# The group rows of the second setup phase are fetched three behind each block instead of 17 at once, and the verdict on the counts is worked out ahead of layer 0's last loop

## The diff under test

In the second setup phase the 17 indirect fetches are issued three at a time behind the copies of blocks 2 to 7, and VectorE waits for those of its own search, by one semaphore for each of the five searches. In layer 0, the five steps that sum up the checks of the counts run at the end of the unrolled part, TensorE's sum over the partitions runs ahead of its `run` and goes to `unit_ps` instead of `post_ps`, and the 12 steps that write the control values run ahead of VectorE's `run`.

```diff
-        groups_in = nc.alloc_semaphore(name="groups_in")
...
+    groups_in = [sem(f"first_groups_in{i}") for i in range(len(SEARCHES))]
+    GROUPS_FROM, GROUPS_EACH = 2, 3
...
-                    if b == 2:
+                    if b == GROUPS_FROM:
                         pool.wait_ge(groups_found, 1)
+                    if b >= GROUPS_FROM:
                         of = dst[0:E // GE * GE].rearrange("(g e) -> g e", e=GE)
-                        for c in range(LIST_CH):
+                        begun = (b - GROUPS_FROM) * GROUPS_EACH
+                        for c in range(begun, min(begun + GROUPS_EACH, LIST_CH)):
                             nc.gpsimd.indirect_dma_start(
                                 group_rows[:, c, :], None, of,
-                                bass.IndirectOffsetOnAxis(ap=group_i[:, c:c + 1], axis=0)).then_inc(groups_in, 16)
+                                bass.IndirectOffsetOnAxis(ap=group_i[:, c:c + 1], axis=0)
+                            ).then_inc(groups_in[c // SEARCH], 16)
...
                 def search(of):
-                    if of[0] == 0:
-                        dve.wait_ge(groups_in, 16 * LIST_CH)
+                    dve.wait_ge(groups_in[of[0] // SEARCH], 16 * len(of))
...
+            cert_ps, cover_ps = unit_ps[0][:, 0:1], unit_ps[0][:, 1:2]
...
                     certify_to(len(STRIPS))
                     dve.wait_ge(certified, len(STRIPS))
+                    find_bad_counts()      # the five steps, moved
                     dve.wait_ge(acc_added, NG + 2)
                     for q in range(NG, LAST_STEP):
                         if q in parts_at:
                             node_parts(*parts_at[q])
+                    control_later()        # the 12 steps, moved; they read cert_ps and cover_ps
...
                 run(dve, DVE_ENGINE, edges, nodes, next_window)
-                if build:
-                    ...                    # the same 5 + 12 steps, on post_ps
...
-                run(pe, PE_ENGINE, edges, nodes)
                 if build:
                     pe.wait_ge(control_step, 5)
-                    nc.tensor.matmul(post_ps[:, 0:2], ones[:, :], found[:, :], start=True, stop=True
+                    pe.wait_ge(evacuated, len(UNITS))
+                    nc.tensor.matmul(unit_ps[0][:, 0:2], ones[:, :], found[:, :], start=True, stop=True
                                      ).then_inc(cert_summed, 1)
+                run(pe, PE_ENGINE, edges, nodes)
```

More of the change, by code:

```diff
@@ L665, in first_nodes @@
     first_row = env["first_row"]
-    groups_in, table_stored, lists_in = env["groups_in"], env["table_stored"], env["lists_in"]
+    table_stored, lists_in = env["table_stored"], env["lists_in"]
     SEARCH = 4
     SEARCHES = [range(c, min(c + SEARCH, LIST_CH)) for c in range(0, LIST_CH, SEARCH)]
+    groups_in = [sem(f"first_groups_in{i}") for i in range(len(SEARCHES))]
+    GROUPS_FROM, GROUPS_EACH = 2, 3
     FOUND_IN = 6 + len(SEARCHES)
@@ L1853, in nodes, with control_link, find_bad_counts, control_later @@
                     node_parts(range(PARTS), b, m)
+                steps_done = [0]
+                def control_link(ins):
+                    steps_done[0] += 1
+                    ins.then_inc(control_step, 1)
+                    dve.wait_ge(control_step, steps_done[0])
+                def find_bad_counts():
+                    control_link(nc.vector.tensor_reduce(found[:, 0:1], cert[:, :], AX.X, ALU.max))
+                    control_link(nc.vector.tensor_reduce(found[:, 1:2], direct[:, :], AX.X, ALU.max))
+                    control_link(nc.vector.tensor_tensor(found[:, 0:1], found[:, 0:1], found[:, 1:2], ALU.max))
+                    control_link(nc.vector.tensor_scalar(found[:, 0:1], found[:, 0:1], COUNT_MAX, None, ALU.is_ge))
+                    control_link(nc.vector.tensor_reduce(found[:, 1:2], cover[:, :], AX.X, ALU.add))
+                def control_later():
+                    dve.wait_ge(cert_summed, 1)
+                    later, later_masked = env["ordered"][1], env["masked"][1]
+                    control_link(nc.vector.tensor_scalar(later[:, :], cert_ps, 0.0, ordered[:, 0:1],
+                                                         ALU.is_equal, ALU.mult))
+                    control_link(nc.vector.scalar_tensor_tensor(out=later[:, :], in0=cover_ps,
+                                                                scalar=float(DENSE_EDGES), in1=later[:, :],
+                                                                op0=ALU.is_equal, op1=ALU.mult))
+                    control_link(nc.vector.tensor_scalar(keep[:, :], later[:, :], -1.0, None, ALU.mult))
+                    make_control(nc, control_link, env["control"][1], later, later_masked, last_f,
+                                 env["passes_f"], env["schedule"])
                 def next_window(p):
```

## What the kernel has to compute

```python
h = relu(layernorm(x)); x = x + L0(h)   # sum over edges of (h @ weight[type])[src], plus h @ loop_weight + bias
h = relu(layernorm(x)); x = x + L1(h)   # concat(h, segment_sum(h[src], dst)) @ W.T + b
h = relu(layernorm(x)); x = x + L2(h)   # edge MLP on (h[src], h[dst], edge_attr), mean over dst, plus h @ Wn + bn
h = relu(layernorm(x)); x = x + L3(h)   # sum over edges of (h[src], edge_attr) @ W1 + b1, then a linear layer
return x
```

## Baseline

| what | value |
|---|---|
| three runs | 5345.15, 5353.68, 5359.69 us |
| profiled execution, its own time | 5347.78 us |
| profiled execution, span | 5346.0 us |
| mean granted TensorE clock | 0.788 of full speed |
| busy share: TensorE, GpSimd, VectorE, ScalarE | 72%, 71%, 43%, 36% |
| DMA | 642.20 MB, mean 120 GB/s |

### Profiler output for the unedited kernel

The page is one execution under the profiler, slowest core; times in us unless marked ns, Lnnn a source line. Parts: engine busy times, 40 slices in busy tenths (PEclk is TensorE's granted clock), DMA queues, the critical chain, the costliest instruction groups (busy, mean ns, idle before and its releaser), DMA issues. The chain is left out here.

```text
span 5346.0 us, 72943 instructions
## 1 busy us (share of the span) xinstructions
PE 3836.6 (72%) x23943; PEld 2744.6 (51%) x23944; DVE 2295.6 (43%) x6093; ACT 1905.2 (36%) x3413; POOL 3820.9 (71%) x4018
## 2 busy tenths in 40 slices
PE   3847667666677776569986666766777776776997
PEld 2436556555444444335544555555565565653444
DVE  6669765555554454323333222323333333332121
ACT  3602444444555555301112333333333333430000
POOL 4177777777777777667755777777777777776776
PEclk7955555556665556589987999999989999988998
DMA  6712333333333333367752222323333333336774
GB/s 206 311 38 65 90 88 91 88 100 94 102 102 94 102 92 103 78 229 255 257 158 70 80 80 80 82 80 82 83 82 83 83 85 83 87 83 208 239 256 139
DMA packets 480364, 642.20 MB, mean 120 GB/s; under 512 B 137923, under 2 KB 335355, under 8 KB 472582
## 3 DMA queue, kind: packets, MB, share of 16 engines
q1 hardware_dynamic: 285188, 423.58, 23.0%
q0 software_dynamic: 126832, 185.13, 14.8%
q10 hardware_dynamic: 67986, 28.96, 2.0%
HBM read 464.29 MB, written 177.73 MB: 120 GB/s over the span
## 5 line engine op out<-in xcount | busy, mean ns | idle before, releaser
L2004 PE MATMUL layer_sum_ps<-layer_sel,layer_msg 128*128 128x128 f32 (+14 forms) x7808 | 1093.7, 292 | 1117.4 <-DVE layer_hidden_acc L1654 540.6
L1236 POOL DMA_INDIRECT layer_msg<-snd_table,idx_src x1536 | 1458.5, 950 | 545.2 <-issue 462.9
L1236 POOL DMA_INDIRECT layer_msg<-rel_table,idx_rel x1536 | 1475.6, 961 | 482.4 <-issue 462.6
L2004 PEld LDWEIGHTS layer_sum_ps<-layer_sel,layer_msg 128*97 128x97 f32 (+2 forms) x7808 | 980.0, 208 | 1348.4 <-issue 1333.0
L1458 ACT CAST layer_strip<-layer_unit_ps 128x1000 fp8e4<-128x1000 f32 (+4 forms) x931 | 785.0, 886 | 986.9 <-PE layer_unit_ps L2045 872.2
L2045 PE MATMUL layer_unit_ps<-layer_frame_hot,layer_low_hot 128*128 128x100 bf16 (+6 forms) x4292 | 787.8, 357 | 134.6 <-ACT layer_strip L1458 71.5
L1236 POOL DMA_INDIRECT layer_msg<-h_table,idx_src x704 | 674.0, 957 | 272.1 <-issue 208.8
L1645 DVE TENSOR_TENSOR layer_msg<-layer_pre_ps,layer_msg 128x512 f32<-128x512 f32 x392 | 271.1, 692 | 1276.9 <-DMA layer_msg<-snd_table,idx_src 1167.7
L2062 PE MATMUL layer_panel_ps<-layer_piece,layer_pairs 128*128 128x504 fp8e4 (+3 forms) x2940 | 655.1, 377 | 35.3 <-DMA layer_piece<-counts 35.3
L2045 PEld LDWEIGHTS layer_unit_ps<-layer_frame_hot,layer_low_hot 128*128 128x128 bf16 x4292 | 483.7, 146 | 339.0 <-ACT layer_strip L1458 200.4
L1654 DVE TENSOR_TENSOR acc<-acc,layer_sum_ps 64x72 f32 (+13 forms) x584 | 120.7, 207 | 1163.5 <-PE layer_sum_ps L2004 1047.7
(11 more groups left out here) (255 smaller groups left out, 3325.6 us busy)
## 6 DMA issues: line engine op xcount, KB each, us to landing
layer_piece<-counts SPq DMA_DIRECT2D x42, 1575.0 KB
layer_attr<-in_edge_attr_dram SPq DMA_DIRECT2D x790, 64.0 KB
rel_table<-first_rows SPq DMA_DIRECT2D x98, 512.0 KB, 2.8
counts<-layer_strip SPq DMA_DIRECT2D x30, 1543.5 KB, 6.0
layer_piece<-counts SPq DMA_DIRECT2D x24, 1600.0 KB
layer_piece<-counts SPq DMA_DIRECT2D x18, 1562.5 KB
layer_rcv<-rcv_table SPq DMA_DIRECT2D x396, 64.0 KB, 1.9
counts<-layer_strip SPq DMA_DIRECT2D x16, 1568.0 KB, 5.9
```

The costliest lines, as they stand in the source:

```text
L1236: nc.gpsimd.indirect_dma_start(msg[g][:, u, 0:2 * D if dense else width], None, of, bass.IndirectOffsetOnAxis(ap=idx[:, at:at + 1], axis=0 ...
L2004: last = nc.tensor.matmul(sum_ps[g % 2][0:sums, 0:span], msg[g][:, u, c0:c1], sel[j][:, u, 0:span], start=n_part == 0, stop=n_part == len( ...
```

## Forecast, written ahead of the run

GpSimd's issue order was taken to bound the second setup phase; 17.4 - 2 + 4.4 - 0.4 = 19.4 us off 5353.7 us gives 5334.3 us, range 5323 to 5346 us.

## On the chip

The kernel needs nearly the same time, 0.41% less.

| kernel | median | lowest to highest | runs |
|---|---|---|---|
| before | 5350.91 us | 5345.15 to 5359.69 | 5 |
| after | 5330.68 us | 5327.75 to 5331.87 | 5 |

The ratio is 0.9959 with a 95% interval of 0.9947 to 0.997: by the ratio 21.9 us less (0.41%), by the medians 20.2 us. The profiled execution took 5331.87 us, its span is 5330.1 us, and the mean granted TensorE clock is 0.788 as before.

What follows compares the result with a forecast made beforehand.

Steps and rivals of the forecast that it cites:

- GpSimd's queue is the limit at block 3, worth 17.4 us: Second setup phase: with three fetches ahead instead of 17, block 3's copy starts near 112.2 us, 17.4 us less.
- The wait for the group numbers stays: Second setup phase: GpSimd still waits for the group numbers up to 108.31 us before the first fetch.
- 2 us taken back for fetches beside stores: Second setup phase: 4.5 MB of fetches now come mostly beside stores keeping DMA at share 0.87; 2 us of gain lost.
- 4.4 us at layer 0's end: End of layer 0: the verdict's chain on VectorE alone, 2278.80 to 2283.22 us before the barrier, goes; 4.4 us less.
- VectorE late by 3 to 4 us in the last loop, absorbed but for 0.4 us: Layer 0's last loop: moved steps delay VectorE 3 to 4 us; TensorE's waits for gathered rows absorb all but 0.4 us.
- Nothing later takes it back: After the setup phase and layer 0: a barrier closes both, so no later part should undo the 19.4 us gain.
- The way to no gain, stores that pace the phase and give 12.8 us back: Setup phase: 4.5 MB at 349 GB/s give back 12.8 us; with the loop 4 us late and changed pacing, 5354 us.

Runs made afterwards that it cites:

- only the verdict moved: Kernel of before with only the verdict on the counts (check sums, control values) moved ahead of layer 0's last loop; 17 fetches at once: 5338.84 us, ratio 0.9988.
- nine and eight at once: Changed kernel with nine group fetches behind block 2's copy and eight behind block 3's, instead of three behind each block: 5332.43 us, ratio 0.9975.

## Afterwards

### Why the prediction was right, and which of its terms were not

The forecast was 5334.3 us, 19.4 us less than before, in a range of 5323 to 5346 us; 5330.68 us was measured, 21.9 us less by the ratio of 0.9959 and 20.2 us by the medians. Of the 3.6 us between the forecast and the measured time, 2.8 us are the starting point: three runs of the kernel before gave 5353.68 us, five gave 5350.91 us. The main cause is GpSimd's issue order in the second setup phase. GpSimd copies half of an operand for each of the 14 blocks of nodes, and TensorE waited 22.67 us for the copy of block 3 before and 4.97 us after. With only the fetches spread the kernel took 17.1 us less than before (0.9956 to 0.998), and with only the verdict moved 6.4 us less (0.9979 to 0.9997). The two add up to 23.5 us, within their intervals the measured whole.

**GpSimd's queue is the limit at block 3, worth 17.4 us: shown.** Block 3's copy stood behind 17 fetches, one every 1.25 us, and started at 129.65 us; behind three it starts at 112.16 us, 17.5 us earlier. With nine fetches ahead it starts at 119.91 us, and layer 0 begins to gather 8.3 us later. With six (each of three issued twice) it starts at 115.79 us.

**The wait for the group numbers stays: right.** The first fetch starts at 108.52 us, as before at 108.31 us.

**2 us taken back for fetches beside stores: no such cost was found.** This is a mis-sized term. From the copy of block 4 to that of block 7 each block takes 10.50 us, as before, while the DMA engines go from 326 to 417 GB/s (350 GB/s before), and ScalarE never waits for a store in 112 to 222 us. Only with the fetched bytes doubled did it wait, 9.4 us in all, and one block was stretched by 3.7 us. The phase did lose 1.6 us behind block 3's copy in the trace of the change, which looks like the term, but that time varies by more than this where the fetches are the same:

| kernel | block 3's copy | first gather of layer 0 | between |
|---|---|---|---|
| before | 129.65 us | 270.63 us | 140.98 us |
| only the verdict moved (17 fetches at once) | 131.50 us | 274.65 us | 143.15 us |
| changed (3 behind each) | 112.16 us | 254.74 us | 142.58 us |
| only the fetches spread (3 behind each) | 111.65 us | 252.19 us | 140.54 us |
| changed, nine and eight at once | 119.91 us | 263.00 us | 143.09 us |
| changed, each fetch issued twice | 115.79 us | 258.94 us | 143.15 us |

The fetches are alike in the first two lines and in the next two, and each pair is 2 us apart. A cost below that scatter can't be told from one trace of each. Much of it goes with the granted clock. In the changed kernel's trace 2.1 us lie at one place, from block 12's copy to block 13's: 10.57 us at a granted clock of 0.68. Before, and with only the fetches spread, that was 8.48 us at 1.00; with nine and eight at once and with each fetch twice it was 9.21 and 9.30 us at 0.81 and 0.82. In the trace with only the verdict moved, 1.2 us lie from block 3's copy to block 4's: 10.50 us at 0.68, against 9.27 us at 0.78 before. The stretch around block 12's copy, in the changed kernel and in the one with only the fetches spread (us, then busy us of PE, PEld, DVE, ACT and POOL, granted clock, DMA share, GB/s):

```profile
223.00:234.00 11.00, 9.86 (x55) 5.15 (x57) 2.39 (x4) 4.43 (x6) 7.07 (x8) 0.69 0.64 237
```

```profile
222.00:231.00 9.00, 7.54 (x57) 4.18 (x58) 3.19 (x5) 4.73 (x6) 7.29 (x9) 1.00 0.73 274
```

Between 1.2 and 2.4 GHz, 0.69 means that part of the stretch ran at the lower level. TensorE had just waited 3.5 us in every one of the six traces, while block 12's copy stood behind six fetches of edge lists in GpSimd's queue; why the clock then fell in some traces and not in others stays open.

**4.4 us at layer 0's end: right.** From VectorE's window step, its last instruction of layer 0's loop, to its first of layer 1 it is 1.37 us instead of 5.86 us, 4.5 us less.

**VectorE late by 3 to 4 us in the last loop, absorbed but for 0.4 us: absorbed in full, and the lateness over-sized.** TensorE's first sum comes 2.5 us later against the last gather. The five summing steps fit into a wait of VectorE for TensorE, which goes from 5.0 to 3.9 us, so only the 12 control steps delay the loop. From the last gather to the end of the window step it is 25.1 us, before 25.4 us.

**Nothing later takes it back: right as far as the traces go.** Layer 0 between its first and last gather took 1982.8 us before and 1985.9 us after, but 1981.5 to 1984.2 us in the four kernels of the experiments, three of which have the changed layer 0, so these 3 us do not follow the change. From layer 1 to the end it took 3061.3 us before, 3063.0 us after, and 3052.5 to 3056.7 us in those four.

**The way to no gain, stores that pace the phase and give 12.8 us back: refuted.** With each fetch issued twice, block 3's copy starts 3.6 us later and layer 0 begins to gather 4.2 us later. That leaves 0.6 us for the doubled bytes in these traces. The time was 2.1 us longer by the ratios of the two kernels, too uncertain to tell from 4 us, but far from the 14 to 17 us that blocks stretched by the bytes would cost.

### What to carry to other kernels

Look in an engine's queue for a short instruction that the bottleneck engine needs and count what is issued ahead of it. Here a copy of 0.94 us stood behind 17 fetches that nobody needed yet; behind three of them it came 17.5 us earlier, and with that alone the kernel took 17.1 us less. Spread such work over the idle gap that the queue has in every block, and check that one block's share fits the gap (three fetches of 1.25 us left 5.6 us of idle time here; eight did not quite fit). The same pattern is still in this kernel: block 12's copy stands behind six fetches of edge lists and starts 17.2 us after block 11's, where blocks 7 and 8 took 12.8 us. No run moved these, so what they are worth is not shown. A chain of small steps that stands alone between the last data and a barrier is worth its whole length where an earlier wait can hold it (4.5 us here).

### What the runs showed of the hardware

- The 16 DMA engines moved 413 to 415 GB/s (share 1.02 to 1.03) with 512 KB stores and indirect fetches of 2 KB rows mixed. At 413 GB/s ScalarE waited for no store; with more fetches on top ScalarE waited for the stores. The Trainium skill, "DMA: Bandwidth & Descriptors", Specifications, gives a ceiling of the SBUF side of 435 GB/s, to which these stretches come close. The same table has about 358 GB/s as the HBM limit of one core, which is 716 GB/s of a stack divided by two cores. Here one core ran alone and 415 GB/s went between SBUF and HBM over 14 us, so that limit did not hold for it, and the measurement decides.
- In the changed kernel an indirect fetch of the second setup phase occupied GpSimd for 0.95 us as a rule, but for 1.34 to 1.37 us in four of the five cases where it came first behind a copy of blocks 3 to 7 (the fifth took 0.97 us). What makes it longer was not tried.
- Two traces with the same fetch code differ by 2 us over this phase, and the kernel of before by 5.4 us between the medians of two chips or sittings (5350.91 and 5345.55 us). A term of 2 us is below what one trace of each kernel can settle; it takes the single blocks inside the traces.
- Over one and the same stretch of code, from block 12's copy to block 13's, the granted clock was 0.68, 0.81, 0.82 and three times 1.00 in six traces, and the stretch took 10.57, 9.21, 9.30 and three times 8.5 us.
